# First attention: one head's four groups per step, four score banks and three for transposed scores

### Which function is being tuned?

```python
# N_QUERY = 4 (groups), N_HEAD = 8, D_HEAD = 8, b = 4, s = 256
q, k, v = x @ Wq.T, x @ Wk.T, x @ Wv.T
qh = q.reshape(b, s, 4, 8, 8);  kh, vh = k.reshape(b, s, 8, 8), v.reshape(b, s, 8, 8)
scores = einsum('bsqhd,bthd->bqhst', qh, kh) * scale
probs = softmax(scores, axis=-1)
a_dot = einsum('bqhst,bthd->bsqhd', probs, vh)
sigma_q = elu(q.reshape(b, s, 4, 64))
a_mem = sigma_q @ memory / (sigma_q @ memory_norm)
out = a_dot * (1 - w) + a_mem * w          # w = sigmoid(memory_weight)
x = layernorm(x + out)
```

### Which lines change?

A step now handles one head: its four groups' scores in four banks (0 to 3), which the output transposes share in turn, then transposed scores in groups of three units in banks 4 to 6, which the query transposes share in turn; the sums move to bank 7. The memory part uses banks 6 and 7, and its tiles come three to a step, behind the scores. Transposed scores lag by four heads, values by five. Where a step has two groups of transposed scores, the second is issued behind the values. The ring of probabilities has 8 places instead of 6 (`a0_wq` and `a0_wk` move into the same stretch of memory, which is theirs until the projections are done), and the reciprocals get two places.

```diff
-        RU, LAG = 3, 6
-        ROUNDS0 = -(-NU // RU) + LAG + 2
+        SB, TB, TLAG = 4, 3, 4
+        HEADS0 = B * NH
+        STEPS0 = HEADS0 + TLAG + 4
+        last_head = [end // NQ - 1 for end in end_of]
+        def groups_T(h):
+            done, todo = max(0, NQ * (h - TLAG) // TB), max(0, NQ * (h - TLAG + 1) // TB)
+            if h == HEADS0 + TLAG:
+                todo += 1
+            return [range(TB * n, min(TB * n + TB, NU)) for n in range(done, todo) if TB * n < NU]
+        def queries_at(h):
+            return [x for x in range(len(CHUNKS)) if last_head[x] == h - 1]
+        def outputs_at(h):
+            return [x for x in range(len(CHUNKS)) if last_head[x] == h - TLAG - 2]
+        def mem_tiles(h):
+            return range(3 * h - 3, min(3 * h, NT)) if 1 <= h <= 3 else range(0)
+        s_slot, o_slot, t_slot, q_slot = {}, {}, {}, {}
+        for h in range(STEPS0):
+            for u in units_of(h):
+                s_slot[u] = len(s_slot) + len(o_slot)
+            for x in outputs_at(h):
+                o_slot[x] = len(s_slot) + len(o_slot)
+            for x in queries_at(h):
+                q_slot[x] = len(t_slot) + len(q_slot)
+            for group in groups_T(h):
+                for u in group:
+                    t_slot[u] = len(t_slot) + len(q_slot)
...
             def memory_dots(t):
-                if t >= 3:
-                    pe.wait_ge(a0_mem_read, t - 2)
+                if t >= 2:
+                    pe.wait_ge(a0_mem_read, t - 1)
...
-            def outputs(x, r):
+            def outputs(x):
                 pe.wait_ge(a0_oT_ready, x + 1)
-                pe.wait_ge(a0_qm_ready, sum(len(chunks_ending(i - 1)) for i in range(r)))
-                if x:
-                    pe.wait_ge(a0_o_read, x)
+                pe.wait_ge(a0_max, o_slot[x] - SB + 1)
...
-            for r in range(ROUNDS0):
-                for t in mem_tiles(r):
+            for h in range(STEPS0):
+                for u in units_of(h):
+                    scores(u)
+                for x in outputs_at(h):
+                    outputs(x)
+                for t in mem_tiles(h):
                     memory_dots(t)
-                for i in range(RU):
-                    for u in round_units(r)[i:i + 1]:
-                        scores(u)
-                    for u in round_units(r - LAG)[i:i + 1]:
+                for x in queries_at(h):
+                    max_rows(x)
+                groups = groups_T(h)
+                for group in groups[:1]:
+                    for u in group:
                         scores_T(u)
-                for x in chunks_ending(r - LAG - 2):
-                    outputs(x, r)
-                for u in round_units(r - LAG - 1):
+                for u in units_of(h - TLAG - 1):
                     values(u)
-                for x in chunks_ending(r - 1):
-                    max_rows(x, r)
+                for group in groups[1:]:
+                    for u in group:
+                        scores_T(u)
...
-            for r in range(ROUNDS0):
-                for u in round_units(r - LAG):
-                    probs(u)
-                for x in chunks_ending(r - LAG - 1):
+            def queries(x):
+                act.wait_ge(a0_scores_T, q_slot[x] + 1)
+                if x >= 2:
+                    act.wait_ge(a0_scores_T, t_slot[end_of[x - 2] - 1] + 1)
+                act.activation(a0_qm[:, x % 2, :], bank[SB + q_slot[x] % TB][:, 0:S], ACT.Copy).then_inc(a0_probs, 1)
+
+            for h in range(STEPS0):
+                for x in outputs_at(h):
                     act.wait_ge(a0_out, end_of[x])
                     if x:
-                        act.wait_ge(a0_o_blocks, x)
-                    act.activation(a0_oT[:, :], bank[6][:, 0:S], ACT.Copy).then_inc(a0_oT_ready, 1)
+                        act.wait_ge(a0_scores, o_slot[x - 1] + 1)
+                    act.activation(a0_oT[:, :], bank[7][:, 0:S], ACT.Copy).then_inc(a0_oT_ready, 1)
+                for x in queries_at(h):
+                    queries(x)
+                for group in groups_T(h):
+                    for u in group:
+                        probs(u)
...
-            for r in range(ROUNDS0):
-                for u in round_units(r):
+            for h in range(STEPS0):
+                for u in units_of(h):
                     row_max(u)
-                if r == 0:
+                for x in outputs_at(h):
+                    norm(x)
+                if h == 0:
                     elu()
-                for t in mem_tiles(r):
+                for t in mem_tiles(h):
                     memory_part(t)
-                for x in chunks_ending(r - LAG - 2):
-                    norm(x)
```

More of the change, by code:

```diff
@@ L158, in build @@
         MW = DKV + 1
-        a0_wq = wk("a0_wq", [P, DC, QW])
-        a0_wk = wk("a0_wk", [P, DC, QW])
         a0_wv = wk("a0_wv", [P, DC, DKV])
@@ L172, in build @@
         a0_neg = wk("a0_neg", [P, QC, N])
+        a0_wq = wk("a0_wq", [P, DC, QW])
+        a0_wk = wk("a0_wk", [P, DC, QW])
         neg_end, arena_at[0] = arena_at[0], neg_at
-        PB = 6
+        PB = 8
         a0_pT = wk("a0_pT", [P, PB, 2 * S])
@@ L179, in build @@
         a0_den = wk("a0_den", [P, NT, NQ])
-        a0_ri = wk("a0_ri", [P, ST * NQ, HC])
+        a0_ri = wk("a0_ri", [P, 2, ST * NQ, HC])
         a0_o = wk("a0_o", [P, 2, ST * NQ, HC * DH])
@@ L195, in build @@
         a0_max = sem("a0_max")
-        a0_qm_blocks = sem("a0_qm_blocks")
-        a0_qm_ready = sem("a0_qm_ready")
         a0_scores_T = sem("a0_scores_T")
@@ L201, in build @@
         a0_oT_ready = sem("a0_oT_ready")
-        a0_o_blocks = sem("a0_o_blocks")
-        a0_o_read = sem("a0_o_read")
         a0_o_added = sem("a0_o_added")
@@ L210, in build, with units_of @@
         end_of = first_of[1:] + [NU]
-        RU, LAG = 3, 6
-        ROUNDS0 = -(-NU // RU) + LAG + 2
[L214 to L221, removed]
+        SB, TB, TLAG = 4, 3, 4
+        HEADS0 = B * NH
+        STEPS0 = HEADS0 + TLAG + 4
+        last_head = [end // NQ - 1 for end in end_of]
+        def units_of(h):
+            return range(NQ * h, NQ * h + NQ) if 0 <= h < HEADS0 else range(0)
+        def groups_T(h):
[20 more added lines that the diff above has]
+                    t_slot[u] = len(t_slot) + len(q_slot)
         PROJ = {n: i + 1 for i, n in enumerate(
@@ L286, in scores @@
                 r = slice(GR * g, GR * g + GR)
-                if u >= RU:
-                    pe.wait_ge(a0_max, u - RU + 1)
+                if s_slot[u] >= SB:
+                    pe.wait_ge(a0_max, s_slot[u] - SB + 1)
                 for st in range(ST):
-                    ins = pe.matmul(bank[u % RU][:, st * S:(st + 1) * S],
+                    ins = pe.matmul(bank[s_slot[u] % SB][:, st * S:(st + 1) * S],
                                     a0_qA[r, c, b * S + st * P:b * S + (st + 1) * P],
@@ L297, in memory_dots, with max_rows @@
                     pe.wait_ge(a0_elu_ready, 1)
-                if t >= 3:
-                    pe.wait_ge(a0_mem_read, t - 2)
+                if t >= 2:
+                    pe.wait_ge(a0_mem_read, t - 1)
                 for c in range(QC):
-                    ins = pe.matmul(bank[3 + t % 3][:, 0:NQ * MW], a0_elu[:, c, t * P:(t + 1) * P], a0_mem[:, c, :],
+                    ins = pe.matmul(bank[6 + t % 2][:, 0:NQ * MW], a0_elu[:, c, t * P:(t + 1) * P], a0_mem[:, c, :],
                                     start=(c == 0), stop=(c == QC - 1))
                 ins.then_inc(a0_memdot, 1)
-            def max_rows(x, r):
+            def max_rows(x):
                 b, c, nh = CHUNKS[x]
-                pe.wait_ge(a0_max, end_of[x])
-                if x:
[L309 to L312, removed]
+                pe.wait_ge(a0_max, s_slot[end_of[x] - 1] + 1)
+                if q_slot[x] >= TB:
+                    pe.wait_ge(a0_probs, q_slot[x] - TB + 1)
                 for st in range(ST):
-                    ins = pe.transpose(bank[7][:, st * P:(st + 1) * P], a0_qtok[:, b * ST + st, c * P:(c + 1) * P],
-                                       ident[:, :])
-                ins.then_inc(a0_qm_blocks, 1)
+                    ins = pe.transpose(bank[SB + q_slot[x] % TB][:, st * P:(st + 1) * P],
+                                       a0_qtok[:, b * ST + st, c * P:(c + 1) * P], ident[:, :])
+                ins.then_inc(a0_scores_T, 1)
             def scores_T(u):
@@ L321, in scores_T @@
                 r = slice(GR * g, GR * g + GR)
[L322 to L325, removed]
+                pe.wait_ge(a0_probs, max(q_slot[x], t_slot[u] - TB) + 1)
+                if u < TB:
                     pe.wait_ge(a0_mem_read, NT)
                 for tc in range(ST):
-                    ins = pe.matmul(bank[3 + u % RU][:, tc * S:(tc + 1) * S],
+                    ins = pe.matmul(bank[SB + t_slot[u] % TB][:, tc * S:(tc + 1) * S],
                                     a0_km[r, HC * c + hl, b * S + tc * P:b * S + (tc + 1) * P],
```

(82 more changed lines are left out.)

### What does the profiler show before the change?

The page is one execution under the profiler, slowest core; times in us unless marked ns, Lnnn a source line. Parts: engine busy times, 40 slices in busy tenths (PEclk is TensorE's granted clock), DMA queues, the critical chain, the costliest instruction groups (busy, mean ns, idle before and its releaser), DMA issues.

```text
span 2375.9 us, 73105 instructions
## 1 busy us (share of the span) xinstructions
PE 1986.8 (84%) x29608; PEld 1479.2 (62%) x29608; DVE 1353.3 (57%) x3327; ACT 1037.3 (44%) x2108; POOL 593.5 (25%) x846
## 2 busy tenths in 40 slices
PE   6998219769898898899898989898888869899874
PEld 4665115557677777777776777776777753666542
DVE  2654673446656656667566566566566622255467
ACT  3345102345545545545545454455455422133344
POOL 3101100033233233332332332332332310033023
PEclk9999558879999999999999998999999959999887
DMA  3000101100000000000000000000000000000000
GB/s 69 1 2 20 55 0 40 40 2 0 20 0 7 20 0 7 20 0 7 20 0 7 20 0 7 20 0 7 20 0 7 0 19 19 1 1 0 1 0 18
DMA packets 50307, 28.09 MB, mean 12 GB/s; under 512 B 27166, under 2 KB 49550, under 8 KB 50254
## 3 DMA queue, kind: packets, MB, share of 16 engines
q1 hardware_dynamic: 50254, 27.36, 4.2%
HBM read 26.31 MB, written 1.05 MB: 12 GB/s over the span
## 4 chain that ended last, share of the span: by engine, by line
PE 55%; DVE 21%; issue 13%; ACT 9%; POOL 1%; DMA 0%; DVEq 0%; ACTq 0%; POOLq 0%; PEld 0%; SPq 0%; PEldq 0%
DVE arena L1579 8%; PE bank L1141 5%; PE bank L1120 3%; PE bank L1061 3%; PE bank L1293 2%; PE bank L290 2%; PE bank L743 2%; PE bank L1078 2%; PE bank L1310 2%; PE bank L340 2%; PE bank L1109 2%; ACT L1323 2%; PE bank L1259 2%; PE bank L1270 2%; PE bank L1286 2%
## 5 line engine op out<-in xcount | busy, mean ns | idle before, releaser
L1579 DVE SCALAR_TENSOR_TENSOR arena<-arena 128x256 f32<-128x256 f32 x672 | 330.1, 539 | 5.7
L1498 POOL TENSOR_TENSOR arena<-arena,quadrant 128x1024 f32<-128x1024 f32 x33 | 66.0, 2001 | 594.8 <-DVE arena L1599 594.8
L1120 PE MATMUL bank<-arena 128*128 128x128 f32 x1024 | 148.8, 289 | 17.9 <-ACT arena L1393 17.9
L1091 PEld LDWEIGHTS bank<-arena 32*32 32x32 f32 x8448 | 85.8, 106 | 124.9 <-issue 124.9
L1091 PE MATMUL bank<-arena 32*32 32x16 f32 x8448 | 97.0, 181 | 64.6 <-DVE arena L1599 61.4
L1349 ACT ACTIVATE arena<-bank 128x256 f32<-128x256 f32 x224 | 88.8, 396 | 138.1 <-PE bank L1070 71.0
L1120 PEld LDWEIGHTS bank<-arena 128*128 128x128 f32 x1024 | 126.7, 195 | 24.0 <-ACT arena L1393 20.9
L1440 ACT ACTIVATE arena<-bank 128x384 f32<-128x384 f32 x99 | 48.7, 492 | 197.8 <-PE bank L1286 115.7
L1657 DVE TENSOR_TENSOR res<-res,bank 128x512 f32 (+1 forms) x34 | 23.4, 688 | 182.0 <-PE bank L1141 182.0
L475 DVE TENSOR_REDUCE arena<-bank 128x2 f32<-128x512 f32 x128 | 80.8, 686 | 68.0 <-PE bank L290 68.0
L1078 PE MATMUL bank<-g_wg,arena 128*128 128x384 f32 x256 | 116.9, 587 | 0.0
(11 more groups left out here) (349 smaller groups left out, 4784.7 us busy)
## 6 DMA issues: line engine op xcount, KB each, us to landing
g_wv<-in_g_wv SPq DMA_DIRECT2D x8, 384.0 KB, 3.7
g_wg<-in_g_wg SPq DMA_DIRECT2D x8, 384.0 KB, 4.2
g_wo<-in_g_wo SPq DMA_DIRECT2D x8, 384.0 KB, 3.2
arena<-in_f_w SPq DMA_DIRECT2D x3, 704.0 KB
m_wi<-in_m_wi SPq DMA_DIRECT2D x16, 128.0 KB, 2.2
g_wk<-in_g_wk SPq DMA_DIRECT2D x16, 96.0 KB, 2.4
g_wq<-in_g_wq SPq DMA_DIRECT2D x16, 96.0 KB, 2.5
m_stage<-in_m_wgT SPq DMA_DIRECT2D x8, 176.0 KB
```

Of the source, the lines that this page charges most:

```text
L1091: ins = pe.matmul(bank[0][r, u * 16:(u + 1) * 16].rearrange("p (b s) -> p b s", s=s), Am[r, u, BLK * q:BLK * q + BLK], TT_c[r, u, :].rearr ...
L1120: ins = pe.matmul(bank[dst + st][:, h * P:(h + 1) * P], src[:, h // 2, st * P:(st + 1) * P], kM[:, h, st * P:(st + 1) * P], start=True, st ...
L1579: ins = dve.scalar_tensor_tensor(y[:, m, :], x[:, m, tap:tap + S], cwb[:, m0 + m, tap:tap + 1], y[:, m, :], ALU.mult, ALU.add)
```

### What were the times without the change?

| | before |
|---|---|
| median of 3 runs | 2371.11 us |
| the profiled execution: its own time | 2377.82 us |
| its span | 2375.9 us |
| granted TensorE clock, mean over the span | 0.909 |
| TensorE busy, 60 to 80 us | 14.91 of 20 us, clock 0.96 |
| TensorE busy, 80 to 100 us | 19.88 of 20 us, clock 0.87 |
| TensorE busy, 100 to 120 us | 19.47 of 20 us, clock 1.00 |
| VectorE and ScalarE busy, 100 to 120 us | 11.95 and 10.60 us |

### Faster or slower?

New time over old: 1.0912, so slower.

The changed kernel takes 2592.86 us (median of 4 runs, 2588.16 to 2594.9), the kernel before 2372.28 us in the same comparison. The ratio is 1.0912, 95% interval 1.0879 to 1.0946: 220.6 us more. The profiled execution took 2593.0 us, its span is 2591.1 us.

What follows compares the result with a forecast made beforehand. TensorE and its hand-overs were taken to set the pace of the first attention's steady part. From 2371 us, 5 for the filling and 2 for the steady part were subtracted: 2364 us, with 2350 to 2381 holding it 8 times in 10.

Steps and rivals of the forecast that it cites:

- The change acts on the first attention.: Scope of the forecast: only the first attention changes, some 170 us of the kernel's 2371 us.
- The strongest way to the slower side: First attention: exponential waits and output transposes add up, 1.5 us per chunk, filling gains nothing: 2386 us; slower by over 0.3%: 0.22.
- The filling: Start of the first attention: scores precede memory tiles, 8 tiles with 12 units take 16 to 17 us instead of 21.7.
- The steady part: First attention's repeating rounds: three heads take 13.7 to 14.7 us against 14.91, most likely near 2 us less over ten chunks.
- The wait: First attention's steady part: value matmuls wait 0.8 to 1.4 us for exponentials in two steps of three.
- The drain stays.: End of the first attention: claimed unchanged, with no gain or loss in the sum.

Runs made afterwards that it cites:

- run 32: Not a follow-up run: the words come from "1617 instructions run 32 times", the recurrent layer's loop of 32 trips.

### Why was the prediction wrong?

**The outcome.** The change made the kernel 220 us slower (2592.86 against 2372.28 us), and its cause is where TensorE's code lies. The change took 125 semaphore waits out of TensorE's program, which moved the code of the recurrent layer's loop, 1617 instructions run 32 times, so that it lay across eight blocks of 256 instructions instead of seven. In this place TensorE's memory for instructions did not keep the loop, and each trip loaded it again: 314 loads of 16 KB instead of 36, 3.0 us of standing at the head of each trip while a block is loaded, then matmuls at half clock, and in most trips a second stretch at half clock behind a second, shorter delay. A trip took 50.7 us instead of 43.7, and from the first head to the last the loop took 213.5 of the 215.2 us by which the two profiled spans differ. This is shown from both sides. With 125 instructions that do nothing put back ahead of the loop, the changed kernel took 2379.2 us (ratio 1.0022 to before, 1.0002 to 1.0042), and with 40 of them 2365.71. The kernel before, without anything of the change, took 2610.83 us when 131 of them moved its loop to the same place across the blocks, and 2389.5 us with 256, which moved it by a whole block.

**"The change acts on the first attention."** This is the step that failed. The forecast summed what the change does to the stage that it edits, and took the rest of the program, over 90% of the time, as fixed. The edit also shortened the instruction stream ahead of a loop that nearly fills the instruction memory. The page before had the hint: 36 instruction loads for a program of 9313 instructions (36.4 blocks of 256) whose loops run many times means that the long loop was kept, and with 1617 instructions in blocks of 256 it touches seven or eight depending on where it begins.

**The strongest way to the slower side** was given as 2386 us, by waits for exponentials and output transposes adding up. The measured time is 207 us beyond it. No rival in the forecast looked outside the stage.

**The filling was to gain 5 us**, with the scores ahead of the memory tiles. It gained more, and before the first tile was read (at 56.72 us): the eighth row maximum ended at 56.1 us instead of 66.0, since the scores no longer stand behind tiles that wait for VectorE. At the 24th maximum the gain was still 9.9 us (76.8 against 86.7).

**The steady part was to gain 2 us, at 13.7 to 14.7 us for a chunk of three heads against 14.91.** The wait came as described: in one step sixteen value matmuls took 2.17 us instead of 1.1, held up by exponentials of their own step. But the chunk of 14.91 us was a slow one. From the 32nd maximum to the last, twelve units took 14.41 us on average before and 14.74 after, so for each unit the steps took longer than the rounds that they replaced, and the term had the wrong sign: from the 24th maximum to the last it took 3.5 us more (127.9 against 124.4).

**"The drain stays."** It did not. From the last row maximum to the layer norm it took 26.7 us instead of 19.1, 7.6 more. With no scores between them, transposed scores, exponentials and the values that need them run one behind the other, and ScalarE stands up to 2.8 us before a group of exponentials, against up to 1.6 before. With -9.9, +3.5 and +7.6 the stage ends 1.2 us later, where 7 us less was forecast. The three terms were mis-sized, and they are small beside the rest. The traces of the runs with added instructions repeat the stage: from its first score to the layer norm it takes 187.2 to 187.9 us in five traces of the old form and 186.2 to 188.6 in three of the new one.

**What stays open.** Of the 7.0 us a trip, 3.0 are the pause. About 3.4 go with the second fall of the clock: the 26 of 30 trips that have it take 51.2 us, the other four 47.2. That leaves some 0.6 us for the slow clock right behind the pause. The first sixteen matmuls do take 2.8 us more there (6.4 us instead of 3.6), but most of it is won back: in these four trips a wait for VectorE behind them is 1.0 us instead of 1.9, and the kernel before has a short fall of the clock at that place in most trips, which is missing here. A pause of 4.9 us alone, made by 48 idle instructions at the head and without loads, cost 6.6 us a trip and never brought the second fall. The delay of TensorE ahead of that fall (0.5 to 2.2 us) ends each time 2.3 to 2.9 us behind the start of a load and is missing in every trip without loads; that the delay causes the fall was not tested by itself. And with the loop begun 196 instructions behind a block's start, where it should just reach the eighth block, only about eleven of the trips loaded it again (99 loads, 2452.29 us). So "eight blocks are too many" holds for a loop that reaches 52 instructions into the eighth, and is undecided close to the edge. Whether the code lies in memory exactly as in the compiled program was not measured, so the edge itself may be off by some instructions; the places that were run are 11, 96, 196 and 227.

### What carries over to other kernels?

Before a change is judged by its stage, compare the instruction loads of the two profiles (the queue called "instruction") and the trips of every long loop behind the edit; a difference there belongs to the layout of the code, and must be taken out before the edit itself is judged. Where a hot loop's code on one engine comes near to the size of its instruction memory, count its instructions and where it begins: here 40 instructions that do nothing, put where TensorE idles, took it from 2592.86 to 2365.71 us. Better is a loop short enough to stay in wherever it begins. The change itself, measured with its code in a good place, is neutral (ratio 1.0022, filler of 125 included). And a stage's pace is read over all of it: one chunk of three heads went from 14.91 to 14.13 us where the average went from 14.41 to 14.74.

### What did the runs show of the hardware?

- TensorE's instructions are loaded in pieces of 16 KB, and a loop of 1617 to 1664 instructions in a good place is kept for all its 32 trips, with no load between its second head and its last. In a bad place each trip makes nine loads (278 more in all), and TensorE stands 2.7 to 3.6 us at the loop's head while a block is loaded. The Trainium skill, "Runtime: NRT & Kernel Launch", section "Instruction fetch mechanics", says that there is "no instruction cache that benefits from spatial locality"; for this loop that holds only in the bad place, and the measurement decides.
- The loss goes by steps as a function of the place: with the loop begun 11 or 96 instructions behind a block's start nothing, with 196 some 82 us, with 227 some 220 to 237 us.
- Behind 30 of the 31 pauses of 2.7 to 3.6 us at the changed kernel's heads the granted clock was 0.50 to 0.64 over the next 4 us, so mostly at 1.2 GHz; behind one of 2.73 us it stayed at 1.00. Behind the pauses of 4.8 to 5.3 us that idle instructions made, without loads, it was 0.50 to 0.60.
- A wait that the profile puts down to another engine can be, as far as the traces tell, one for instructions: where the loop is loaded again, TensorE started 0.5 to 2.2 us behind the end of the ScalarE operation that it waits for, and where nothing is loaded 0.05 us behind it.
- An instruction that only waits for a semaphore long reached took some 60 ns ahead of the third layer (256 of them: 15 us), and about 103 ns at the head of the loop (48 of them: 4.9 us).
